# A routed expert layer behind an attention loop: three tiles of the expert with the most tokens are computed while the loop drains, and the tile tables are made in pieces between them

**Profiler page.** One profiled execution on the slowest core, in us unless ns is written; L12 is line 12 of the kernel. 1 busy time (PEld: TensorE's weight loads), 2 busy tenths in 40 slices (PEclk: granted clock), 3 DMA queues, 4 the chain that ended last, 5 costly groups with the idle time before them and its releaser, 6 DMA issues.

```text
span 877.5 us, 19817 instructions
## 1 busy us (share of the span) xinstructions
PE 812.4 (93%) x6049; PEld 767.2 (87%) x6049; DVE 686.9 (78%) x1637; ACT 634.6 (72%) x1980; POOL 367.8 (42%) x531
## 2 busy tenths in 40 slices
PE   5998999999999999429999999999999999999993
PEld 4846899999999998329999999999999999999993
DVE  7667888888898778674787877878788787878771
ACT  3557898898889887235777777777777787777771
POOL 3021377687688667600332322333222334334322
PEclk9999999999999999858999999999999999999998
DMA  8044801410400204644253623666446445555312
GB/s 290 2 132 148 256 31 38 134 38 26 145 32 32 86 26 136 232 103 126 43 140 100 187 46 77 178 165 160 133 103 188 102 92 133 150 140 137 57 25 24
DMA packets 78732, 96.41 MB, mean 110 GB/s; under 512 B 10343, under 2 KB 66083, under 8 KB 78627
## 3 DMA queue, kind: packets, MB, share of 16 engines
q1 hardware_dynamic: 63955, 76.07, 28.5%
q0 software_dynamic: 13584, 18.03, 11.3%
q10 hardware_dynamic: 1088, 1.06, 0.5%
HBM read 117.19 MB, written 31.42 MB: 169 GB/s over the span
## 4 chain that ended last, share of the span: by engine, by line
PE 84%; DMA 5%; SPq 4%; DVE 3%; issue 2%; ACT 1%; DVEq 0%; POOL 0%; POOLq 0%; ACTq 0%
PE banks L311 25%; PE banks L312 24%; PE banks L313 24%; PE banks L1241 4%; PE banks L1379 2%; DMA valmat_dram<-val_st 2%; PE banks L1312 2%; PE banks L1173 1%; SPq L554 1%; DMA expert_in<-blank 1%; PE banks L1209 1%; DMA valmat_dram<-late_f 1%; PE banks L1197 1%; PE banks L1224 1%; DMA wkv_sb<-in_L_xattn_Wkv 0%
## 5 line engine op out<-in xcount | busy, mean ns | idle before, releaser
L863 POOL DMA_INDIRECT result<-res,tok_id x73 | 120.4, 1649 | 201.2 <-ACT res L1070 183.5
L311 PE MATMUL banks<-tok_t_hi,wgt_hi 128*128 128x256 f32 x704 | 201.9, 287 | 2.9 <-DVE tok_t_lo L1773 2.8
L312 PE MATMUL banks<-tok_t_lo,wgt_hi 128*128 128x256 f32 x704 | 200.3, 285 | 0.0
L313 PE MATMUL banks<-tok_t_hi,wgt_lo 128*128 128x256 f32 x704 | 200.3, 285 | 0.0
L1789 DVE TENSOR_TENSOR wgt_lo<-wgt,wgt_hi 128x704 fp32r<-128x704 f32 (+1 forms) x192 | 165.7, 904 | 19.3 <-ACT wgt_hi L1028 19.1
L961 ACT ACTIVATE prob<-banks,row_min 128x77 f32<-128x77 f32 x512 | 161.6, 375 | 3.4 <-DVE row_min L1577 3.4
L1028 ACT ACTIVATE wgt_hi<-wgt 128x704 fp32r (+3 forms) x192 | 143.9, 801 | 18.0 <-DVE wgt_lo L1768 11.1
L311 PEld LDWEIGHTS banks<-tok_t_hi,wgt_hi 128*128 128x128 f32 x704 | 135.8, 193 | 5.2 <-DVE wgt_lo L1789 3.1
L312 PEld LDWEIGHTS banks<-tok_t_lo,wgt_hi 128*128 128x128 f32 x704 | 135.9, 193 | 0.0
L313 PEld LDWEIGHTS banks<-tok_t_hi,wgt_lo 128*128 128x128 f32 x704 | 135.9, 193 | 0.0
L961 ACT ACTIVATION_READ_ACCUMULATOR prob<-banks,row_min 128x1 f32 x512 | 131.4, 259 | 0.0
(11 more groups left out here) (249 smaller groups left out, 2137.2 us busy)
## 6 DMA issues: line engine op xcount, KB each, us to landing
wgt<-in_L_ffn_Wg SPq DMA_DIRECT2D x33, 704.0 KB
wgt<-in_L_ffn_Wu SPq DMA_DIRECT2D x33, 640.0 KB
wgt<-in_L_ffn_Wd SPq DMA_DIRECT2D x33, 640.0 KB
tok<-expert_in SPq DMA_DIRECT2D x32, 258.0 KB
single_wgt<-in_L_ffn_Wg SPq DMA_DIRECT2D x9, 704.0 KB
single_wgt<-in_L_ffn_Wu SPq DMA_DIRECT2D x9, 640.0 KB
single_wgt<-in_L_ffn_Wd SPq DMA_DIRECT2D x9, 640.0 KB
valmat_f<-valmat_dram SPq DMA_DIRECT2D x4, 1197.0 KB, 6.3
```

The costliest lines, as they stand in the source:

```text
L311: nc.tensor.matmul(to, a[0], b[0], start=first, stop=False)
L312: nc.tensor.matmul(to, a[0], b[1], start=False, stop=False)
L313: return nc.tensor.matmul(to, a[1], b[0], start=False, stop=last)
L863: nc.gpsimd.indirect_dma_start(out, bass.IndirectOffsetOnAxis(ap=tok_id[i][:, a:a + 1], axis=0), res[i][:, a, :], None, compute_op=ALU.add ...
```

**Timings so far.**

| | before |
|---|---|
| median of 3 runs | 880.22 us (879.32 to 880.75) |
| profiled execution, its own time | 879.26 us |
| its span | 877.5 us |
| TensorE matmul busy | 812.4 us (93%) |
| VectorE busy | 686.9 us (78%) |
| ScalarE busy | 634.6 us (72%) |
| GpSimd busy | 367.8 us (42%) |

**Task.**

```python
# x: (4, 1024, 256); ctx: (4, 77, 256); fside: (4, 16); 16 heads of 64; 9 experts, inner size 704, top 2
def xattn(x, latents, shift, scale, ...):          # called with ctx, norm(x), fside, fside
    xn = layernorm(x, ln1_w, ln1_b)
    ln = layernorm(latents, ln2_w, ln2_b)
    q = ln @ Wq
    k, v = jnp.split(xn @ Wkv, 2, axis=-1)
    ...                                            # 16 heads each
    q = q * (1.0 + scale[:, None, :, None]) + shift[:, None, :, None]
    attn = softmax(einsum('bihd,bjhd->bhij', q, k) * 64 ** -0.5)
    return einsum('bhij,bjhd->bihd', attn, v).reshape(b, -1, INNER) @ Wout
def ffn(x, Wr, Wg, Wu, Wd):
    probs = softmax(einsum('bsh,he->bse', x, Wr))
    topk_w, topk_idx = jax.lax.top_k(probs, 2)
    topk_w = topk_w / jnp.sum(topk_w, axis=-1, keepdims=True)
    cw = jnp.zeros((T, E)).at[jnp.arange(T)[:, None], idxf].add(wf)
    hidden = silu(einsum('th,ehi->tei', xf, Wg)) * einsum('th,ehi->tei', xf, Wu)
    return einsum('tei,eih,te->th', hidden, Wd, cw)
x = x + xattn(ctx, norm(x), fside, fside, ...)
x = x + ffn(norm(x), Wr, Wg, Wu, Wd)
```

**Patch.**

`EARLY = 3` pair tiles are put ahead of the table's tiles. After 27 blocks are counted, VectorE finds the expert with the most rows so far (`find_most`), and SyncE loads its weights into `spare_wgt` (laid over the token stream's buffer, and later the buffer of the singles' weights) and the first two of its tiles. The first tile's gate-up units 0 and 1 stand in the step that drains block 31; its rounding is in the last steps of the loop. The table is made in four pieces between the hidden units of the first two tiles, and covers 29 pairs and 8 singles. No weights of experts 0 and 1 are loaded ahead; pair 0's weights are asked for when the table is there. Four of the nine tails are stored from GpSimd's queue instead of ScalarE's. Small buffers of the loop are moved so that they outlive it.

```diff
+EARLY = 3
+EARLY_ROWS = EARLY * W
+EARLY_SEEN = 27
+NP = 2 * B * S // W - EARLY
+NS = 8
+SINGLES_AFTER = (2, 6, 10, 13, 17, 21, 24, 28)
 SEGS = 2 * E
+assert EARLY_SEEN * 2 * P >= E * EARLY_ROWS
 SPARE = 5 * W
 ROWS = E * REGION + SPARE
 GATE, TOKEN = D, D + 1
...
+TILES = [(WB, n - EARLY) for n in range(EARLY)]
...
+        spare_wgt = sb("spare_wgt", [P, WCOLS], F32, late)
...
-        single_wgt = sb("single_wgt", [P, WCOLS], F32, ffn)
...
+                if t < EARLY:
+                    rows = expert_in[0:E * REGION].rearrange("(e r) d -> e r d", e=E)[bass.ds(most_expert, 1), t * W:(t + 1) * W, :]
+                    sp.dma_start(tok[t % 2][:], rows.rearrange("e (a p) d -> p (e a) d", p=P)).then_inc(tok_loaded[t % 2], 16)
+                    return
...
+            sp.wait_ge(most_found, 1)
+            most_expert = sp.value_load(most_id[0:1, 0:1], min_val=0, max_val=E - 1)
+            sp.wait_ge(sums_stored, 16 * B)
+            load_gate_up(most_expert, spare_wgt[:], early_gu_loaded)
             sp.wait_ge(scores_done, T * len(SCORE_BANKS))
-            for i in range(2):
-                load_gate_up(i, loaded_weights(i), wgu_loaded[i])
-                load_down(i, loaded_weights(i), wd_loaded[i])
+            for i in range(4):
+                sp.wait_ge(scattered[i], 32 * len(range(i, EARLY_SEEN, 4)))
+            for t in range(2):
+                load_tokens(t)
+            load_down(most_expert, spare_wgt[:], early_d_loaded)
             store_sums(T - TB, T - 2)
-            store_sums(T - 2, T)
+            store_sums(T - 2, T, last_stored)
+            sp.wait_ge(tok_turned, 1)
+            sp.wait_ge(tok_noted, 1)
+            load_tokens(2)
             sp.wait_ge(tail_row_made, 1)
-            for e in range(ACT_TAILS, E):
-                store_tail(sp, e)
+            for e in range(POOL_TAILS, E):
+                store_tail(sp, e, tails_stored)
             sp.wait_ge(table_ready, 1)
+            load_pair_gate_up(0)
+            load_pair_down(0)
 
             for i in range(4):
                 sp.wait_ge(scattered[i], 32 * (T // 4))
             sp.wait_ge(spare_stored, 16 * (SPARE // W))
-            sp.wait_ge(tails_stored, 16 * E)
-            for t in range(2):
-                load_tokens(t)
+            sp.wait_ge(tails_stored, 16 * (E - POOL_TAILS))
+            sp.wait_ge(pool_tails_stored, 16 * POOL_TAILS)
+            sp.wait_ge(tok_turned, 2)
+            sp.wait_ge(tok_noted, 2)
+            load_tokens(EARLY)
             sp.wait_ge(fresh_ready, 1)
...
+            pool.wait_ge(tail_row_made, 1)
+            for e in range(POOL_TAILS):
+                store_tail(pool, e, pool_tails_stored)
...
+                if s == T:
+                    for u in range(UNITS):
+                        early_round(u)
+                elif s == T + 1:
+                    early_down_round()
+                elif s == T + 2:
+                    nc.scalar.activation(row_sum[0][:, 0:1], eps[:], ACT.Silu)
...
+                if s == T + 1:
+                    tok_move(0)
...
+            def early_round(u):
+
+                if not u:
+                    act.wait_ge(early_gu_loaded, WEIGHT_LOADS)
+                hi, src = (gate_up_of(w) for w in (wgt_hi[0], spare_wgt))
+                for c0, c1 in UNIT_COLS[u]:
+                    ins = nc.scalar.activation(hi[:, :, c0:c1], src[:, :, c0:c1], ACT.Copy)
+                ins.then_inc(early_hi, 1)
+
+            def early_down_round():
+
+                act.wait_ge(early_d_loaded, WEIGHT_LOADS)
+                for p0, p1 in PIECES[2 * KT:]:
+                    nc.scalar.activation(wgt_hi[0][:, p0:p1], spare_wgt[:, p0:p1], ACT.Copy).then_inc(early_hi, 1)
...
-            for u in range(UNITS - 1):
-                round_pieces(0, u, loaded_weights(0))
-            act.wait_ge(tail_row_made, 1)
-            for e in range(ACT_TAILS):
-                store_tail(act, e)
-            act.wait_ge(pads_zeroed, 1)
-            round_pieces(0, UNITS - 1, loaded_weights(0))
-            act.wait_ge(fresh_ready, 1)
-            src = weights_of(1)
-            round_pieces(1, 0, src)
-            for t in range(2):
-                tok_move(t)
-            for u in range(1, UNITS):
-                round_pieces(1, u, src)
-            act.wait_ge(sums_stored, 16 * (B + 2))
+            for s in range(T + 4):
+                step(s, s)
+            tok_move(1)
             for t in range(NT):
+                if t == EARLY:
+                    act.wait_ge(fresh_ready, 1)
+                    act.wait_ge(pads_zeroed, 1)
+                    act.wait_ge(sums_stored, 16 * (B + 1))
                 if is_pair(t):
                     pair_step(t)
...
+                if s == T + 1:
+                    gate_up(0, 0)
...
+                if s == T:
+                    tok_turn(0)
...
+                if s == T + 1:
+                    gate_up(0, 1)
+                    tok_turn(1)
...
+                elif t:
+                    pe.wait_ge(tail_row_made, 1)
+                    pe.wait_ge(slot_ready, T)
+                else:
+                    pe.wait_ge(att_added, T)
+                w = [down_of(x[half_of(t)]) for x in (wgt_hi, wgt_lo)]
...
-                for u in range(UNITS):
+                for u in range(0 if t else UNITS - 1, UNITS):
                     gate_up(t, u)
-                    if u == UNITS - 2 and t:
+                    if u == UNITS - 2:
                         tok_turn(t + 1)
                         down(t - 1)
...
+            def find_most():
+
+                dve.wait_ge(ranks_done, EARLY_SEEN + 1)
+                nc.vector.tensor_tensor(seen[0:1, :], bank[7][0:1, 16:16 + E], region_start[0:1, :], ALU.subtract)
+                settle()
+                nc.vector.max(top_seen[0:1, :], seen[0:1, :])
+                settle()
+                nc.vector.max_index(most_id[0:1, :], top_seen[0:1, :], seen[0:1, :]).then_inc(most_found, 1)
+                settle()
+                nc.vector.tensor_tensor(most[0:1, :], expert_ids[0:1, :], most_id[0:1, 0:1].to_broadcast([1, E]), ALU.is_equal)
...
+                if s == EARLY_SEEN + 4:
+                    find_most()
+                if s == T + 1:
+                    tok_rest(0)
...
+                if s == T:
+                    early_rest(0)
+                elif s == T + 1:
+                    early_rest(1)
+                    early_rest(2)
...
+            def table_counts():
+
+                nc.vector.tensor_copy(next_row[:], bank[7][:, 32:32 + E])
+                settle()
+                nc.vector.tensor_copy(tail_row[:], next_row[:]).then_inc(tail_row_made, 1)
+                nc.vector.scalar_tensor_tensor(out=rows_end[:], in0=most[:], scalar=-float(EARLY_ROWS), in1=next_row[:],
+                                               op0=ALU.mult, op1=ALU.add)
+                settle()
+                nc.vector.tensor_tensor(pair_rows[:], rows_end[:], pair_start[:], ALU.subtract)
+                nc.vector.tensor_tensor(count[:], rows_end[:], region_start[:], ALU.subtract)
...
+            def early_rest(u):
+
+                dve.wait_ge(early_hi, u + 1)
+                hi, lo, src = (gate_up_of(w) for w in (wgt_hi[0], wgt_lo[0], spare_wgt))
+                for c0, c1 in UNIT_COLS[u]:
+                    ins = nc.vector.tensor_tensor(lo[:, :, c0:c1], src[:, :, c0:c1], hi[:, :, c0:c1].bitcast(F32), ALU.subtract)
+                ins.then_inc(early_split, 1)
+
+            def early_down_rest():
+
+                zero_pads(0)
+                for n, (p0, p1) in enumerate(PIECES[2 * KT:]):
+                    rows = FHALF if n else P
+                    dve.wait_ge(early_hi, UNITS + n + 1)
+                    nc.vector.tensor_tensor(wgt_lo[0][0:rows, p0:p1], spare_wgt[0:rows, p0:p1],
+                                            wgt_hi[0][0:rows, p0:p1].bitcast(F32), ALU.subtract).then_inc(early_split, 1)
 
...
+            for s in range(T + 4):
+                step(s, s)
+            table_counts()
+            hidden(0, 0)
+            tok_rest(1)
+            table_tiles()
+            hidden(0, 1)
+            hid_rest(0, 0)
+            table_experts()
+            hidden(0, 2)
+            hid_rest(0, 1)
+            table_rows()
+            hid_rest(0, 2)
+            hidden(1, 0)
+            early_down_rest()
+            dve.wait_ge(sums_stored, 16 * (B + 1))
+            hid_rest(1, 0)
+            table_slots()
+            hidden(1, 1)
+            hid_rest(1, 1)
+            tok_rest(2)
+            single_segments()
+            hidden(1, 2)
+            hid_rest(1, 2)
+            single_rows()
+            settle()
+            zero_pads(1).then_inc(pads_zeroed, 1)
+            for t in range(EARLY - 1, NT):
                 if is_pair(t):
                     pair_step(t)
                 else:
```

(174 more changed lines are left out.)

235 lines of the change are left out of this document (108 added, 127 removed).

**Effect.** The edit saved 2.9% of the run time.

| | before | after |
|---|---|---|
| median | 879.77 us (878.57 to 880.75, 4 runs) | 854.51 us (852.69 to 854.76, 4 runs) |
| ratio to before | | 0.9711, 95% interval 0.9693 to 0.9728 |
| span of the profiled execution | 877.5 us | 853.1 us |
| TensorE matmul busy | 812.4 us (93%) | 805.5 us (94%) |

The account below looks back on a forecast made before the run. TensorE was taken to lack work before the tiles and be fed behind them: start at 404 us + 440.7 = 844.7 us, about 847 us as measured median; likeliest 846 us, range 836 to 858 us.

Parts of the forecast that it names:

- The bound of the region: Between attention loop and tiles, TensorE lacks work (2.8 of 28.9 us busy), held by counts, tail stores, their DMA, then tokens.
- Two gate-up units in the drain, which ends at 368 us: Two of the first early tile's three gate-up units and a turn fit the drain's holes; it ends at 368, not 366 us.
- The table's first tile begins at 404 us: Of the three early tiles' 37.2 us some 30 remain after the drain: 398 us at best, plus 6 us of waits.
- 6 us on waits for VectorE's tables and for weights: In the early tiles, VectorE's tables (about 10 us busy) and the next expert's late-requested weights were put at 6 us.
- From there 440.7 us to the end: Table phase of 29 pairs and 8 singles: 461 - 12.4 - 7.9 = 440.7 us, ending at 844.7 us.
- the 461 us of the kernel before: Before the change, 30 pairs and 9 singles run from 416.5 us to the span's end at 877.5 us.
- The prices themselves: In the tile phase a pair is worth 12.4 us and a single 7.9 us, from stretches of 45.1 and 57.5 us.

**Why the forecast held, and which of its steps missed.**

**The main cause.** The time fell from 879.77 to 854.51 us because TensorE, which waited for routing, tails and tokens between the attention loop and the tiles (17.9 us for the first tile's tokens alone), computes three tiles there: it is busy 25.3 us from 361.8 to 390.7 us where it was busy 2.8 us. One single tile less is a separate part: taken alone from the kernel before, it brings 9.8 us (ratio 0.9888, interval 7.7 to 12.0 us; by the tiles' steps in the traces a single is 7.8 us). The early tiles, with all that was changed for them, bring the rest: 15.5 us by the ratios (0.9888 - 0.9711 = 0.0177 of 877.5 us), give or take 3 us. They would have brought some 7 us more: the change left a wait of 7.4 us for the tokens of the table's second tile, and with these tokens asked for ahead of the first single's weights the kernel took 843.83 us (ratio 0.9629). The time forecast was about 847 us and the gain 33 us; 854.5 us is in the range, and the gain measured was 25 us.

**The bound of the region: right.** The forecast said that TensorE lacks work between the loop and the tiles and is fed behind them. After the change TensorE's waits behind 425 us are 7.1 us in all, and one single left out of the kernel before showed in full.

**Two gate-up units in the drain, which ends at 368 us: too early.** The last ranks, the drain's last products for the router, are multiplied at 372.7 us, before the change at 366.2 us. The two units are not what moved them: with both behind the drain the ranks still came at 370.8 us, and with the same drain in another kernel at 369.8 us. What stayed in the loop then are, above all, ScalarE's roundings and VectorE's rests for the early tile: the turn of the last probabilities waits 2.55 us for VectorE where it waited 0.98 us. That these splits are the cause of the rest was not isolated.

**The table's first tile begins at 404 us: 2.4 us too early, and partly by luck.** It began at 406.36 us. The drain ended 4.7 us later than forecast. The three tiles behind it took 33.6 us instead of 36: the forecast had put 6 us on waits for VectorE's tables and for weights, and TensorE waited 3.2 us, 2.5 of them for the first hidden unit. That VectorE's tables can hold the tiles was right: with both tables made in one go this wait was 13.0 us.

**From there 440.7 us to the end: 6 us short, and this is the step that missed.** It took 853.1 - 406.4 = 446.7 us. The forecast took over the 461 us of the kernel before, less a pair and a single, as if the phase ran alike whatever its start. It put nothing on the tokens of the table's second tile, which SyncE asks for behind two pairs' conditional loads and a single's weights. In the kernel before, this queue asked for the first two tiles' tokens from 382.6 us on, when the tails had landed. In the kernel after, the tails landed 11.6 us later, the queue asked for one tile's tokens at 394.2 us, and reached the second's at 413.2 us. TensorE, now ahead, wanted them at 412.3 us and had them at 419.7 us, and its turn and down product behind the wait took 1.4 us longer. Where the wait stood before the change it was 1.98 us. Two smaller differences went the other way. The forecast counted its 461 us from 416.5 us, but the third tile's first matmul came at 417.57 us, 1.1 us later. And a pair takes 12.28 to 12.40 us in the trace of the kernel after, where it took 12.42 us: some 2 us over 29 pairs, as much as executions differ. The prices themselves, 12.4 us for a pair and 7.9 us for a single, were right: the tiles' steps give 12.4 and 7.8 us. The sum of the phase: 440.7 + 7.4 + 1.4 - 1.1 - 2 = 446.4 us, measured 446.7. With the tokens early, the phase took 438.4 us.

**What the wait hid.** While it stood, two parts of the change looked nearly worthless: the table in pieces (2.8 us) and the gate-up units in the drain (2.1 us), both with intervals that overlap. With the tokens early the table in pieces is worth 8.9 us. The units are worth 3.8 us there, which is not clearly more than 2.1 us; but moving them behind the drain had shortened the wait from 7.4 to 3.5 us, so it took up most of the 4.8 us by which the tiles came later. The Trainium skill's page "DMA: Bandwidth & Descriptors" (Anatomy of one DMA — SWDGE (gpsimd) path) says that a semaphore wait happens on the issuing sequencer, before dispatch, and not in the DMA engines. The trace agrees: the tail wait on SyncE's queue ends near 394 us and nothing behind it is issued earlier, and with nothing but the order of that queue changed TensorE's wait for the second table tile's tokens fell from 7.4 to 0.7 us.

**What to carry to other kernels.**

When an engine is brought forward by filling its idle time, list what its next steps wait for, in the order in which the issuing queue reaches them: a queue that waits on a late event and then issues in program order may not have moved forward at all (here it moved back by 11.6 us), and what is needed soonest must stand first in it, ahead of loads needed two tiles later and ahead of conditional loads. When a part of a change seems to bring nothing, look for a wait just behind it that takes up any delay, remove this, and measure the part again. And take the cost of a repeated piece from steps within one trace. The difference of two kernels' long stretches, 9.8 us here, holds 28 times the small difference of their pairs as well as the one single of 7.8 us.

**What the runs showed of the hardware.**

A conditional load that is not needed is not free for the queue that holds it: the loads of two pairs, twelve instructions of 0.08 to 0.3 us that were all skipped, kept SyncE's queue from 396.7 to 408 us with their reads of the table and the steps between, and in the stretch from 396.5 to 407 us the DMA engines moved 43 GB/s; a single's real load, six instructions, took 408.2 to 412.4 us of it.

Behind its wait of 7.41 us TensorE was slow for a while: the four turns at 419.7 us took 1.11 us and those at 399.24 us 0.60 us. The mean granted clock from 406.36 to 424.4 us is 0.81 of full speed, a mean of stretches at the two levels of 1.2 and 2.4 GHz: it is 1.00 from 408 to 412 us, 0.67 from 420 to 424 us, when TensorE was busy again, and 1.00 from 424 to 428 us. The Trainium skill's page "TensorE: Matmul & The Clock Gate" (Part 1: The HAM clock gate) says that the throttled clock is the default and activity releases it; the trace agrees. In the kernel with the early tokens the turns took 0.66 us.

Four tails stored from GpSimd's queue were issued from 380.4 to 384.7 us, and the chain of waits puts 9.22 us between the last issue and its landing:

```profile
384.03 9.22 DMA expert_in<-blank
```

They stand behind GpSimd's last scatters, which it issued up to 380.4 us. In the kernel before, with the four tails on ScalarE's queue and the others on SyncE's, the four were issued from 369.0 to 373.8 us, and the last step took 6.67 us. The later tails and SyncE's queue behind them are what the tokens waited for. Whether the tails would land sooner from ScalarE's queue, which has to make the early tiles' hidden units in that time, was not tried.
